# Reordering the opening of a two-layer transformer kernel: statistics, normalisation, query copies, weight splits and idle transposes

**Profile.** One profiled execution on the slowest core, in us unless ns is written; L12 is line 12 of the kernel. 1 busy time (PEld: TensorE's weight loads), 2 busy tenths in 40 slices (PEclk: granted clock), 3 DMA queues, 4 the chain that ended last, 5 costly groups with the idle time before them and its releaser, 6 DMA issues.

```text
span 536.4 us, 9550 instructions
## 1 busy us (share of the span) xinstructions
PE 506.7 (94%) x3272; PEld 386.1 (72%) x3272; DVE 360.6 (67%) x971; ACT 334.3 (62%) x615; POOL 268.3 (50%) x309
## 2 busy tenths in 40 slices
PE   6889999999998999999999999889999998799997
PEld 6756655665654578888888988766767676468886
DVE  4697777777786567757666556977777778527542
ACT  4238677778668655564577454357777776776641
POOL 8185444322431156767878687352452313336781
PEclk9979999999999999999999999979999999999999
DMA  8300000000111021232323232100000000011231
GB/s 262 127 2 0 2 11 0 2 1 1 30 31 30 31 60 59 89 91 88 90 88 97 82 90 88 60 0 2 1 2 1 0 3 0 3 31 59 89 99 39
DMA packets 10414, 24.69 MB, mean 46 GB/s; under 512 B 1664, under 2 KB 3200, under 8 KB 10368
## 3 DMA queue, kind: packets, MB, share of 16 engines
q1 hardware_dynamic: 10368, 24.10, 14.5%
HBM read 23.04 MB, written 1.05 MB: 45 GB/s over the span
## 4 chain that ended last, share of the span: by engine, by line
PE 80%; DVE 9%; ACT 4%; issue 4%; POOL 2%; DMA 0%; POOLq 0%; DVEq 0%; ACTq 0%
PE psum L381 15%; PE psum L383 14%; PE psum L382 14%; PE psum L512 10%; PE psum L535 9%; PE psum L522 8%; PE psum L447 5%; DVE maxes L864 3%; PE psum L387 2%; ACT probsT L1240 2%; PE psum L692 1%; DVE masked_scores L870 1%; PE psum L499 1%; ACT normed L1190 1%; DVE xT_lo L805 1%
## 5 line engine op out<-in xcount | busy, mean ns | idle before, releaser
L1240 ACT ACTIVATE probsT<-psum 128x512 f32<-128x512 f32 (+3 forms) x256 | 128.6, 519 | 65.9 <-PE psum L522 64.3
L1427 POOL TENSOR_TENSOR we_lo<-stage_w,we_hi 128x768 fp32r<-128x768 f32 x46 | 85.2, 1852 | 66.5 <-ACT we_hi L1310 66.0
L512 PE MATMUL psum<-kT,qT 128*128 128x512 f32 (+3 forms) x256 | 106.7, 421 | 11.6 <-DVE maxes L870 4.2
L864 DVE TENSOR_REDUCE maxes<-psum 128x1 f32<-128x512 f32 x128 | 85.7, 686 | 32.8 <-PE psum L512 31.6
L522 PE MATMUL psum<-qT,kT 128*128 128x512 f32 (+3 forms) x256 | 94.6, 380 | 1.9 <-ACT probsT L1240 1.5
L512 PEld LDWEIGHTS psum<-kT,qT 128*128 128x128 f32 x256 | 49.1, 192 | 47.9 <-DVE maxes L864 25.3
L870 DVE CUSTOM_DVE_ANT_0 masked_scores<-psum,causal_mask 128x128 f32<-128x128 f32 (+3 forms) x128 | 60.8, 487 | 25.6 <-PE psum L512 25.3
L381 PE MATMUL psum<-xT_hi,we_hi 128*128 128x512 f32 x184 | 73.7, 401 | 0.0
L383 PE MATMUL psum<-xT_hi,we_lo 128*128 128x512 f32 x184 | 72.6, 395 | 0.0
L382 PE MATMUL psum<-xT_lo,we_hi 128*128 128x512 f32 x184 | 72.3, 393 | 0.0
L1520 POOL TENSOR_TENSOR h_lo<-probsT,h_hi 128x512 fp32r<-128x512 f32 x46 | 60.9, 1324 | 18.3 <-ACT h_hi L1333 18.3
(11 more groups left out here) (183 smaller groups left out, 1033.2 us busy)
## 6 DMA issues: line engine op xcount, KB each, us to landing
stage_w<-in_stream_w SPq DMA_DIRECT2D x46, 384.0 KB, 3.0
stage_qkv<-in_wqkv SPq DMA_DIRECT2D x2, 768.0 KB, 6.4
resid<-in_x SPq DMA_DIRECT2D x2, 512.0 KB, 5.4
out<-resid SPq DMA_DIRECT2D x8, 128.0 KB, 2.5
b_qkv<-in_bqkv SPq DMA_DIRECT2D x2, 384.0 KB, 5.6
stage_wo<-in_wo SPq DMA_DIRECT2D x2, 256.0 KB, 6.6
b_o<-in_bo SPq DMA_DIRECT2D x2, 128.0 KB, 5.7
rope_tables<-in_rope SPq DMA_DIRECT2D x1, 256.0 KB, 8.2
```

Of the source, the lines that this page charges most:

```text
L512: mm = pe.matmul(PS[:, BANK_S1[u % 2], 0:keys], QT[g % 2][:, h // 2, qt * P:(qt + 1) * P], KT[g % 2][:, h, 0:keys], start=True, stop=True)
L864: dve.tensor_reduce(MX[g % 2][:, h, qt:qt + 1], PS[:, BANK_S1[u % 2], 0:keys], AX.X, ALU.max).then_inc(s1_reduced, 1)
L1240: act.activation(PT[:, u % NRING, q0:SEQ], PS[:, BANK_S2[u % 2], q0:SEQ], ACT.Exp, scale=SCALE).then_inc(exp_done, 1)
L1427: pool.tensor_tensor(WE[n % WRING][1][:, :], stage_w[n % 2][:, :], WE[n % WRING][0][:, :].bitcast(F32), ALU.subtract).then_inc(we_lo, 1)
```

**Old kernel.**

| what | value |
|---|---|
| median of 3 runs | 539.18 us |
| the profiled execution's own time | 538.39 us |
| its span in the profile | 536.4 us |
| TensorE busy | 506.7 us (94%) |
| VectorE, ScalarE, GpSimd busy | 67%, 62%, 50% |
| chain that ended last | TensorE 80%, VectorE 9%, ScalarE 4%, issue 4% |
| granted TensorE clock, mean of the run | 0.986 |
| VectorE copy of a turned query block (line 857), 128x512 | 0.68 us to 0.69 us each |

**Computes.**

```python
def reference(x, ...):                       # x: 2 x 512 x 256
    x = x + L0_attn(layernorm(x))            # 16 heads of 16, rotary positions, no mask
    x = x + L0_moe(layernorm(x))             # 16 experts, 4 chosen, plus a shared one
    x = x + L1_attn(layernorm(x))            # causal
    x = x + L1_ffn(layernorm(x))             # 704 wide, silu(gate) * up, down
    return x

def _layernorm(x, axis=-1, eps=1e-05):
    m, v = jnp.mean(x, axis, keepdims=True), jnp.var(x, axis, keepdims=True)
    return (x - m) / jnp.sqrt(v + eps)
```

**Change tried.**

- The load of x comes in three parts (tiles 0-1, 2-3, 4-7) instead of two, and the statistics of tiles 0-1 wait for the first part alone.
- TensorE turns each normalised tile of half 0 when that tile is there. The two warm-up loops have 9 and 7 rounds of four transposes instead of 14 and 11.
- VectorE does the four statistics of half 1 ahead of the first projection's eviction, alternates eviction and rotation, copies the hi part of the keys itself, and computes the variances of half 1 ahead of the first query copy.
- In step -1 the two query copies go from VectorE to ScalarE; half 1 is normalised by ScalarE instead of GpSimd.
- ScalarE does split 1 after the hi parts of half 0, and one activation with Exp after the first key copies. GpSimd does split 2 after step 1.
- In step -1, units 2 to 15, TensorE does two transposes of the identity into a bank that nobody reads, ahead of each unit's score.

```diff
-WARM_UP = (14, 11)
+IDLE_TURNS = 2
+WARM_UP = (9, 7)
...
-DVE_NORMS, POOL_NORMS = ((0, 0), (1, 1)), ((0, 1), (2, 1))
-ACT_NORMS = ((1, 0), (2, 0), (3, 0), (3, 1))
-SHIFTS = ((2, 0), (3, 1))
+DVE_NORMS, POOL_NORMS = ((0, 0), (1, 1)), ((2, 1),)
+ACT_NORMS = ((0, 1), (1, 0), (2, 0), (3, 0), (3, 1))
+SHIFTS = ((0, 1), (2, 0), (3, 1))
...
+        def k_hi(layer, s):
+            src = QK[s] if layer else ROPED[s]
+            k2 = KS[s][:, :, :].rearrange("p r (a b d) -> p r a b d", a=2, b=2)[:, :, :, 0, :]
+            return k2, src[:, 1].unsqueeze(2).broadcast_to([P, TPB * HPG, 2, HD])
...
-            for half in range(2):
-                load(X[:, TPB * half:TPB * (half + 1), :], x[:, TPB * half:TPB * (half + 1), :], x_in[half])
+            for part, tiles in enumerate((slice(0, 2), slice(2, TPB), slice(TPB, TILES))):
+                load(X[:, tiles, :], x[:, tiles, :], x_in[part])
...
                 for u in range(4 * TPB):
+                    if m == -1 and 2 <= u:
+                        for _ in range(IDLE_TURNS):
+                            pe.transpose(PS[:, BANK_O, 0:P], ident[:, :], ident[:, :])
...
-            for c in range(CH):
-                norm_to_features(0, 0, c)
+            for t in range(TPB):
+                pe.wait_ge(normed, t + 1)
+                for c in range(CH):
+                    mm = pe.transpose(PS[:, norm_bank(0, 0, c), t * P:(t + 1) * P], XN[:, t, c * P:(c + 1) * P],
+                                      ident[:, :])
+                    if t == TPB - 1:
+                        mm.then_inc(xT_ready, 1)
...
+            def split_first_hi():
+
+                dve.wait_ge(rope_done, 2)
+                dve.wait_ge(zeroed, 1)
+                dve.tensor_copy(*k_hi(0, 0)).then_inc(stack_hi, 1)
...
-                    if has_b and u == 3:
+                    if has_b and u == 3 and m + 1:
                         take_qT(m + 1, 1)
...
-                    if has_a and u == FIRST_TURN:
+                    if has_a and u == FIRST_TURN and m + 1:
                         take_qT(m + 2, 0)
...
-            dve.wait_ge(x_in[0], 16)
             for t in tiles_of(0):
+                if t % 2 == 0:
+                    dve.wait_ge(x_in[t // 2], 16)
                 statistics(t)
...
+            dve.wait_ge(x_in[2], 16)
+            for t in tiles_of(1):
+                statistics(t)
             for unit in range(2):
                 take_qkv(0, unit)
-            for unit in range(2):
                 rope(unit)
+            split_first_hi()
             split_first_lo()
+            variances(1)
             take_qT(0, 0)
-            dve.wait_ge(x_in[1], 16)
-            for t in tiles_of(1):
-                statistics(t)
-            variances(1)
             root(0, 1)
+            shift(0, 1)
...
+            def take_qT(g, p):
+
+                act.wait_ge(qT_ready, 2 * g + p + 1)
+                act.copy(QT[g % 2][:, p, :], PS[:, (T0, T1)[p], :]).then_inc(qT_taken, 1)
...
+                    if m == -1 and u == 3:
+                        take_qT(0, 1)
...
+                    if m == -1 and u == FIRST_TURN:
+                        take_qT(1, 0)
...
             split_weights(0)
-            split_weights(1)
             for c in range(CH):
                 norm_hi(0, 0, c)
+            split_weights(1)
             split_weights(2)
-            for part in range(2):
-                split_hi(0, part)
+            split_hi(0, 0)
+            root(0, 1)
             for h in range(2):
                 take_kT(0, h)
-            root(0, 1)
+            act.activation(SD[:, 0:TPB], ident[:, 0:TPB], ACT.Exp)
+            for t in tiles_of(1):
+                normalise(0, t)
...
-                if c == -1:
-                    normalise(2 * layer, 1)
+                if layer and c == -1:
+                    normalise(2, 1)
...
             split_weights(1)
             pool.wait_ge(rope_in, 16)
-            split_weights(2)
             for c in range(-1, GROUPS):
                 attention_step(0, c)
+                if c == 1:
+                    split_weights(2)
```

More of the change, by code:

```diff
@@ L224, in two_layers @@
         ROUTE = (FIRST, SECOND)
-        x_in = [sem(f"x_in{half}") for half in range(2)]
+        x_in = [sem(f"x_in{part}") for part in range(3)]
         rows_in, tables_in = sem("rows_in"), sem("tables_in")
@@ L395, in norm_to_features @@
                     if (l, half) in names:
-                        pe.wait_ge(s, names.index((l, half)) + 1)
+                        pe.wait_ge(s, (names.index((l, half)) + 1) * (TPB if names is DVE_NORMS else 1))
                 to_features(half, c, norm_bank(l, half, c))
@@ L798, in normalise @@
                 for t in tiles_of(half):
-                    ins = dve.tensor_scalar(XN[:, t, :], X[:, t, :], MV[:, t, 0:1], RSTD[:, t:t + 1],
-                                            ALU.subtract, ALU.mult)
-                ins.then_inc(normed, 1)
+                    dve.tensor_scalar(XN[:, t, :], X[:, t, :], MV[:, t, 0:1], RSTD[:, t:t + 1],
+                                      ALU.subtract, ALU.mult).then_inc(normed, 1)
             def take_lo(n, half, c, bank):
@@ L1101, in finish @@
                     dve.tensor_tensor(X[:, tile, :], y, X[:, tile, :], ALU.add).then_inc(out_ready, 1)
-            dve.wait_ge(x_in[0], 16)
             for t in tiles_of(0):
+                if t % 2 == 0:
+                    dve.wait_ge(x_in[t // 2], 16)
                 statistics(t)
             variances(0)
-            dve.wait_ge(std_ready, 1)
-            dve.reciprocal(RSTD[:, 0:TPB], SD[:, 0:TPB]).then_inc(rstd_ready, 1)
+            root(0, 0)
             normalise(0, 0)
@@ L1232, in split_hi @@
                 else:
-                    k2 = KS[s][:, :, :].rearrange("p r (a b d) -> p r a b d", a=2, b=2)[:, :, :, 0, :]
-                    act.copy(k2, src[:, 1].unsqueeze(2).broadcast_to([P, n, 2, HD])).then_inc(stack_hi, 1)
+                    act.copy(*k_hi(layer, s)).then_inc(stack_hi, 1)
             def exponentials(g, u):
@@ L1525, in add_bias @@
                 if half:
-                    pool.wait_ge(normed_pool, layer + 1)
+                    pool.wait_ge((normed_act, normed_pool)[layer], 1)
                 elif layer:
@@ L1529, in add_bias @@
                 else:
-                    pool.wait_ge(normed, 1)
+                    pool.wait_ge(normed, TPB)
                 own = X[:, TPB * half:TPB * (half + 1), :]
```

**Predicted.** TensorE, busy 94% of the span, was the bound, except in the opening (a VectorE and ScalarE chain) and step -1 (VectorE). The terms 3.5 + 1.4 + 1.8 + 0.8 - 0.3 = 7.2 us gave 532.0 us, range 529.0 to 535.5.

**Effect.** Run time went down by 0.56%.

The changed kernel takes 536.21 us, the median of 6 runs (535.05 to 536.28), against 539.23 us for the kernel before (6 runs, 538.19 to 539.96). The ratio is 0.9944, with a 95% interval from 0.9933 to 0.9956: faster by 3.0 us. The forecast was 532.0 us with 529.0 to 535.5 as its range, so the direction was right, the time lies 0.7 us above the range, and the gain was under half of the 7.2 us that were forecast.

A forecast was written before the change was run, and what follows sets the result against it.

The forecast's parts named there:

- the opening: Work up to the first reduction: it would start near 21.6 instead of 25.10 us, 3.5 us earlier.
- moving query copies off VectorE: Step -1, where VectorE was said to set the pace: two copies of 0.68 us leave it, saving 1.4 us.
- holding TensorE's clock with idle transposes: Idle transposes keep the clock up from 33 to 41 us: 1.2 us in step -1, 0.6 us in step 0.
- a table load of ScalarE's: Step 0 loses the 1.28 us load ahead of its first exponential, of which some 0.8 us counts.
- the transposes' own time: Idle transposes take about 3 us of TensorE, mostly in its waits, and cost perhaps 0.3 us.
- 0.9 us for the projection: Opening: projection starts about 0.9 us earlier, as the second weight cast no longer stands ahead of the hi parts.
- 0.80 us for a wait: Opening: alternating eviction and rotation on VectorE fills the 0.80 us wait before the second eviction.
- 0.61 us for a key copy: Opening: the key copy of 0.61 us runs beside ScalarE's query copy.
- nearly 1.5 us for the statistics: Opening: half 1's statistics delay the first reduction nearly 1.5 us; moved into VectorE's wait for the projection they cost nothing.
- the weights' arrival: Opening: the weights' arrival at 9.43 us was named as the bound on the projection's earlier start.
- The forecast's way to a slower kernel: Clock falls in projection and step -1; 28 half-speed transposes bind, GpSimd's split delays rotations: near 541 us; chance of slower 0.03.
- what is saved before step 1 reaches the end whole: After step 1 the rest is TensorE's and unchanged, so earlier savings should reach the end whole.

**Why the gain was 3.0 us and not 7.2 us.**

The direction and the place of the gain were right, its size was not. The forecast was 3.5 us from the opening (the work up to the first row maximum), 1.4 us from moving query copies off VectorE, 1.8 us from holding TensorE's clock with idle transposes, 0.8 us from a table load of ScalarE's that an early Exp activation takes off the path, less 0.3 us for the transposes' own time: 7.2 us. The failed steps are the opening's size, the copies' worth, and the table load counted beside the clock. Step -1 is the first of the attention steps, which takes 16 row maxima on VectorE while TensorE makes the scores and the projection of the next group; step 0 follows it.

**The main cause of the measured gain is the new opening; without it the other parts brought nothing that can be measured.** The first row maximum is taken at 22.57 instead of 25.10 us in the two profiles. Of these 2.5 us, 1.6 us are left at the sixth. With the idle transposes alone the old kernel took 539.21 us, with the early Exp activation alone 539.09 us, with both 539.12 us, against 539.0 to 539.3 us without; for both together the interval reaches from 1.1 us faster to 0.6 us slower. Every kernel with the new opening was faster than the old one, also with the transposes left out (537.10 us), with the Exp activation left out (537.81 us) and with the copies back on VectorE (536.16 us). On the new opening the two parts do count: without the transposes 0.9 us of the gain went, without the Exp activation 1.6 us. The new opening with neither of them was not run, so what it brings by itself is open; if the two losses simply added up, 0.5 us would be left to it.

The timed runs do not rank the parts of the opening. With the statistics of half 1 put back alone the changed kernel took 535.99 us, as fast as with them moved, though its first row maximum came 2.2 us later and it was 1.4 us behind at the ninth of step 0. Its profile has 1.00 of the clock from 462 to 470 us and 0.76 from 344 to 358 us, where the changed kernel's has 0.79 and 0.63: what the opening lost, later stretches gave back.

The other parts of the opening are the order of the loads, casts and evictions, the warm-up, and the normalisation of half 1 on ScalarE; none was run alone. The shorter warm-up shows in the traces: in four profiles with the old opening the 56 transposes took 7.76, 7.99, 8.34 and 9.26 us, and the turn of the first tiles began behind them, at 10.38, 10.52, 10.86 and 11.77 us. In six profiles with the changed loop of 36 it began at 9.40 or 9.41 us each time, and the projection at 12.74 to 12.79 us instead of 13.08 to 14.41 us. The nearest run is the changed kernel with 48 and 40 transposes in its two loops: its turn began at 9.81 us and its first row maximum came 1.1 us later, yet it took 535.88 us, with a higher mean clock (0.989 in each of its five executions, against 0.983 or 0.987). So a gain in time from the shorter warm-up is not shown. The Trainium skill, in "TensorE: Matmul & The Clock Gate", section "Part 1: The HAM clock gate (the "warmup" mystery)", says that the same kernel sees its clock rise after a different number of slow matmuls from run to run; the traces agree: of the same 56 transposes 14, 16, 20 and 28 followed each other at about 0.21 us, the rest at about 0.11 us, and the loop took 7.76, 7.99, 8.34 and 9.26 us.

**The opening's 3.5 us was the largest mistake.** It measured 2.5 us at the first reduction and 1.6 us at the sixth. (The four savings that the forecast names for it, 0.9 us for the projection, 0.80 us for a wait, 0.61 us for a key copy and nearly 1.5 us for the statistics, add up to 3.8 us, of which it took 3.5.) Three things were missed. The projection was forecast 0.9 us earlier and came 0.4 us earlier (12.74 against 13.16 us). The forecast named the weights' arrival as its bound, but with their cast at 9.31 us in one profile of the new opening and 9.91 us in another the projection began at 12.74 us both times; the bound is the chain of statistics and normalisation of half 0. And that chain began no earlier, though the first tiles came 0.4 us earlier (statistics at 5.83 instead of 6.27 us): VectorE's next small addition, from the variances, ended at 8.39 us in both kernels and held what follows. These are its row and that of the GpSimd memset beside it in the timeline before the change:

```profile
6.56 1.81 POOL L1412 MEMSET kT<- 128x2048 f32 x1
...
8.12 0.27 DVE L774 TENSOR_SCALAR var_eps<-mean_var 128x4 f32<-128x4 f32 x1
```

and after it:

```profile
6.56 1.80 POOL L1442 MEMSET kT<- 128x2048 f32 x1
...
7.74 0.65 DVE L788 TENSOR_SCALAR var_eps<-mean_var 128x4 f32<-128x4 f32 x1
```

In all eleven profiles the addition started anywhere from 7.39 to 8.14 us and ended at 8.39 to 8.41 us, just behind the end of the memset at 8.36 to 8.38 us; the same operation takes 0.17 us at 20.70 us, with no memset beside it. That the one waits for the other is read from this agreement; no run moved the memset. The Trainium skill, in "SBUF — State Buffer", section "SBUF: two separate sides", says that of a GpSimd operation and a VectorE operation in a two-port mode whichever starts first gets the port pair that they share "for the whole instruction; the other fully blocks". The rows agree, with an addition that ends 0.02 us behind the memset however early it starts; that it runs in such a mode is not shown by them.

Second, alternating eviction and rotation was to save the wait of 0.80 us before the second eviction. The first rotation operation of VectorE before the change:

```profile
16.64 0.42 DVE L841 TENSOR_TENSOR roped<-qkv,rope_tables 128x256 f32<-128x256 f32 x1
```

After the change, GpSimd's weight split, the first rotation operation and the last one:

```profile
12.94 2.64 POOL L1453 TENSOR_TENSOR wqkv_lo<-stage_qkv,wqkv_hi 128x1152 fp32r<-128x1152 f32 x1 [3.54 <-ACT wqkv_hi L1331]
...
15.06 0.81 DVE L854 TENSOR_TENSOR roped<-qkv,rope_tables 128x256 f32<-128x256 f32 x1
...
18.50 0.42 DVE L858 TENSOR_TENSOR roped<-roped,rotated 128x256 f32<-128x256 f32 x1
```

The rotations end at 18.92 instead of 19.52 us (before the change the last one started at 19.09 us and took 0.43 us), 0.60 us earlier, of which 0.42 us is the earlier projection: alternating saved 0.2 us and not 0.8. The first rotation operation took 0.81 us instead of 0.42 us, beside a GpSimd split that ran until 15.58 us (before the change until 13.71 us). It took 0.81 to 0.83 us in the three profiles in which it started 0.5 us ahead of that split's end, and 0.41 to 0.43 us in the eight others. That the split held it up, by 0.4 us, is read from this agreement; no run moved the split.

Third, the statistics of half 1, which VectorE did between the first query copy and the first reduction, were to "cost nothing" in the wait for the projection. They do, and they did delay the first reduction, but TensorE used that time for the projection of the next group. When the reductions begin earlier those matmuls fall between the scores instead: TensorE is busy for 5.00 of 5.00 us from 23 to 28 us, where it had been for 4.21 us, and the first five reductions take 4.98 instead of 4.03 us. Putting the statistics back delayed the first reduction by 2.2 us and the sixth by 1.4 us only.

**The query copies were worth nothing, not 1.4 us.** The forecast took VectorE for the pace of step -1 because it was busy for most of it. With the two copies of 0.68 us back on VectorE the time was 536.16 us instead of 536.21 us, and step -1 took 14.29 instead of 14.21 us (to the first reduction of step 0). The beginning of the step is TensorE's (from 23 to 28 us it is busy for 5.00 of 5.00 us and VectorE for 3.94), and VectorE waits for scores there.

**Holding the clock was sized rightly where it was looked for, and was given back elsewhere.** The forecast had 1.2 us for step -1 and 0.6 us for step 0. From the 11th to the 16th reduction 5.10 us pass in the kernel before, with a granted clock of 0.53 from 33 to 40 us, and 3.86 us after: 1.2 us. But the slow time moved rather than vanished. The old kernel with the transposes alone saved 1.16 us there and lost 1.14 us to a half-clock stretch between 23 and 28 us. Every profile taken has one or more such stretches at the lower of TensorE's two levels (1.2 GHz instead of 2.4) between 13 and 41 us; what differs is where, and so what it costs. Between 14.3 and 17.7 us, where VectorE's rotations are about as late as the slow matmuls, it cost 0.14 us: with TensorE's wait ahead of the projection filled with twelve transposes the clock stayed up, and the second eviction came at 16.70 instead of 16.84 us. In the start of step -1, where scores and projection crowd TensorE, a slow stretch cost 2.6 us in that same execution. The forecast's way to a slower kernel had the shorter warm-ups and the gaps around the turns of the tiles make the clock fall. Longer warm-ups left the stretch in the projection in place (13.3 to 16.7 us); with the gap filled it was gone, in the one profile taken. Its other half, rotations of the next group delayed by GpSimd, did not come: they began at 24.83 instead of 26.90 us.

**The table load's 0.8 us was right, for a kernel whose clock holds.** Between the changed kernel and the one without the early Exp activation, both at full clock there, the distance grows by 0.8 us over the load. In the old kernel the slow matmuls stood beside the load, and taking the load away alone gained 0.2 us in the trace and nothing in the time. From the 11th reduction of step -1 to the ninth of step 0 the old kernel took 15.16 us, 14.92 us with the Exp activation alone, 14.00 us with the transposes alone and 13.21 us with both; the changed kernel takes 13.29 us. Counting the load's 0.8 us beside 1.8 us for the clock counted a part twice: 1.4 us were forecast for step 0, 0.6 us for the clock and 0.8 us for the load, and from the last reduction of step -1 to the ninth of step 0 the changed kernel gains 0.6 us, for both.

**That what is saved before step 1 reaches the end whole did not hold in this pair of profiles.** The lead over the kernel before, taken between the same instructions of the two profiles, stood at 3.5 us up to 344 us. Then 0.5 us went where the granted clock was 0.63 instead of 0.76 (344 to 358 us), and 1.2 us where it was 0.79 instead of 1.00 (462 to 470 us). The timed runs put the average gain at 3.0 us. Whether these later stretches fall lower on the whole with the new opening, or by chance in this execution, stays open: the kernel with the copies back on VectorE has both losses in its profile, those with longer warm-ups and with the statistics back have neither and keep their leads of 2.5 and 2.2 us to the end, and the medians of the three lie within 0.3 us of each other.

So of the 7.2 us, 1.9 us (3.5 less 1.6) were a start of step -1 that came less early than worked out or was used up at once by TensorE's own work, 1.4 us were copies off the path, and 0.8 us were counted twice, in the clock and in the table load; the 0.3 us that the transposes were to cost did not show. This leaves the 3.4 us that the trace shows at the ninth reduction of step 0, of which the end of this execution had 1.8 us and the timed medians had 3.0 us.

**What to carry to other kernels.**

Before a delay of one engine is counted as a gain, look at what the other engines do during it: if the engine that comes next uses that time for work that it must do anyway, only the part beyond that work is won. Ask for each stretch which engine is without a gap in it, since a mean over a whole step hides that its start belongs to one engine and its end to another. A stretch at half clock that ends together with another wait is one gain and not two, and filling idle time with dummy matmuls can move such a stretch into a dearer place; compare several profiles before one of them is used as the price. Equal times of two variants do not show that the edit between them is worth nothing, when their traces differ in a slow stretch far behind the edit.

**What the runs showed of the hardware.**

- In eleven profiles a small VectorE operation, which takes 0.17 us with no memset beside it, took 0.25 to 1.00 us and always ended at 8.39 to 8.41 us, behind the end of a GpSimd memset of 128x2048 elements; data that arrived earlier was of no use there.
- The first VectorE rotation operation of 128x256 took 0.81 to 0.83 us when it started 0.5 us ahead of the end of a GpSimd weight split, and ended 0.28 to 0.29 us behind it (three profiles); otherwise it took 0.41 to 0.43 us.
- The same warm-up loop of 56 transposes took from 7.76 to 9.26 us in four executions, so a loop of a fixed count ends up to 1.5 us later in one run than in another.
- None of the eleven profiles was free of stretches at half of TensorE's full clock up to 41 us; even with twelve transposes in the wait ahead of the projection the clock was 0.50 from 23 to 28 us.
- Repeated runs of one kernel fall into groups that lie about 1 us apart: the twelve of the kernel with the copies on VectorE lie at 535.05 to 535.30, 536.14 to 536.45 and 537.75 to 537.97 us, with a mean granted clock of 0.987 to 0.990, 0.983 to 0.987 and 0.980 to 0.984. The distance of two single profiles is thus no measure of a change of 1 us; the same instructions have to be compared stretch by stretch.
